# Delta rule: ScalarE's decays directly behind u, its DMA issues behind them, X's copy and reset in other chunks

## The edit

On ScalarE, `decays` stands directly behind `back_u`, and `fetch_d` and `send_m`, which issue four DMAs each, stand behind `decays`. X's copy (`turn_x`) moves from chunk 4, behind u, to chunk 5, between the decays of the state and u. X's reset (`fresh_x`) for a group moves from chunk 0 of the iteration of the group before to chunk 6 of the one before that, with one reset ahead of the loop. In `decays`, the wait for GpSimd's qg stands ahead of dq alone instead of ahead of dk.

```diff
@@ -1112,12 +1112,13 @@
             def decays(e):
 
                 before(act, mad, e)
-                before(act, qgd, e)
                 stand(act, argd, e + 1, act_stood)
                 for i in range(U):
                     last = A(dk[:, i, :], arg_p[:, i * C:(i + 1) * C], ACT.Exp,
                              bias=s.lnb[:, bass.ds(e, 1), i:i + 1].rearrange("p o u -> p (o u)"))
                 last.then_inc(dkd, 1)
+                if not (isinstance(e, int) and e <= 0):
+                    stand(act, qgd, e, act_stood)
                 A(dq[:, :, :].rearrange("p u c -> p (u c)"), arg_p[:, U * C:2 * U * C], ACT.Exp).then_inc(dqd, 1)
 
             def fresh_x(G):
@@ -1148,23 +1149,25 @@
             def iteration(g, head, par, c, back):
 
                 n = g * CB + c
+                early = back or g == -1
                 if back:
                     k_turned(n, g, c)
                     if 0 < c < CB - 1:
                         state_decays(n, g, c)
+                if early and c == 5:
+                    turn_x(g + 1)
+                if early and c == 6:
+                    fresh_x(g + 2)
+                if back:
                     back_u(n, head, g, c)
-                if (back or g == -1) and c == 5:
+                decays(n + LAG + 1)
+                if early and c == 5:
                     fetch_d(g + 1, not back)
-                if (back or g == -1) and c == 0:
+                if early and c == 0:
                     send_m(g + 1, not back, 1 - par)
-                if back or g == -1:
-                    if c == 0:
-                        fresh_x(g + 1)
-                    if c == 4:
-                        turn_x(g + 1)
-                decays(n + LAG + 1)
 
             act.wait_ge(ready0, 2)
+            fresh_x(0)
             for n in range(FIRST, 0):
                 iteration(n // CB, 0, n // CB % 2, n % CB, False)
             with act.Fori(0, H) as head:
```

## What the kernel has to compute

```python
def step(S, inp):
    q_t, k_t, v_t, b_g, b_beta = inp
    S = S * jnp.exp(b_g)[..., None, None]
    kv = jnp.einsum('mbhk,mbhkv->mbhv', k_t, S)
    dv = (v_t[None] - kv) * b_beta[..., None]
    S = S + k_t[..., :, None] * dv[..., None, :]
    o_t = jnp.einsum('mbhk,mbhkv->mbhv', q_t, S)
    return (S, o_t)
...
_, ys = jax.lax.scan(step, S0, (qt, kt, vt, gt, bt))
o = jnp.einsum('tmbhv,hm->bthv', ys, mode_w)
```

## Where the time went without the edit

| what | value |
| --- | --- |
| measured time, median of 3 | 3200.06 us |
| the profiled execution's own time | 3188.91 us |
| its span | 3187.1 us |
| TensorE matmuls busy | 2363.0 us (74%) |
| VectorE busy | 1797.6 us (56%) |
| GpSimd busy | 1497.0 us (47%) |
| ScalarE busy | 1280.6 us (40%) |
| mean granted TensorE clock | 0.903 |
| ScalarE, kt (L1093) | 256 times, mean 392 ns |
| ScalarE, dk (L1118) | 1088 times, mean 333 ns; idle before it 111.0 us |
| ScalarE, u (L1108) | 1024 times, mean 315 ns; idle before it 454.8 us, 403.9 of it for u2 (L1264) |
| GpSimd, qg (L1210) | 271 times, mean 729 ns; idle before it 537.1 us, 391.6 of it for dq (L1121) |

### Its profile

The page is one execution under the profiler, slowest core; times in us unless marked ns, Lnnn a source line. Parts: engine busy times, 40 slices in busy tenths (PEclk is TensorE's granted clock), DMA queues, the critical chain, the costliest instruction groups (busy, mean ns, idle before and its releaser), DMA issues. The chain is left out here.

```text
span 3187.1 us, 116570 instructions
## 1 busy us (share of the span) xinstructions
PE 2363.0 (74%) x42871; PEld 1855.7 (58%) x42871; DVE 1797.6 (56%) x4534; ACT 1280.6 (40%) x4539; POOL 1497.0 (47%) x1527
## 2 busy tenths in 40 slices
PE   4842688778788788788788788788312489799997
PEld 3311567666666667667667666667212378655554
DVE  5541566566566566566566566566566556533333
ACT  2641344444444444444444444444212246422221
POOL 0206777567667667667667667567100035300000
PEclk7975799999999999999999999899766799899999
DMA  1374333233233233233233333221100000000000
GB/s 45 140 197 99 70 64 81 56 64 81 56 64 81 55 68 77 55 68 78 55 64 82 55 68 77 55 45 38 21 0 0 15 1 0 21 10 20 10 20 13
DMA packets 565622, 172.52 MB, mean 54 GB/s; under 512 B 479392, under 2 KB 540480, under 8 KB 564544
## 3 DMA queue, kind: packets, MB, share of 16 engines
q1 hardware_dynamic: 425664, 156.43, 21.0%
q10 hardware_dynamic: 139392, 8.67, 3.5%
HBM read 107.83 MB, written 57.15 MB: 52 GB/s over the span
## 5 line engine op out<-in xcount | busy, mean ns | idle before, releaser
L1191 POOL TENSOR_TENSOR t<-qk,tab 128x512 f32<-128x512 f32 x544 | 679.7, 1271 | 7.8 <-DMA qk<-qk_d 7.8
L1210 POOL TENSOR_TENSOR qg<-kq,dq 128x256 f32<-128x256 f32 x271 | 197.5, 729 | 537.1 <-ACT dq L1121 391.6
L1108 ACT ACTIVATE u<-bank,modew 128x64 f32<-128x64 f32 x1024 | 238.1, 315 | 454.8 <-DVE u L1264 403.9
L927 PE MATMUL bank<-s,qt 64*64 64x64 f32 x8224 | 363.4, 225 | 53.0 <-issue 34.0
L1198 POOL TENSOR_TENSOR kq<-t 128x512 f32<-128x512 f32 x272 | 345.3, 1269 | 51.9 <-POOL t L1191 43.0
L1259 DVE TENSOR_TENSOR ma<-pair,dk 128x512 f32<-128x512 f32 x271 | 187.5, 692 | 309.0 <-PE pair L973 304.6
L927 PEld LDWEIGHTS bank<-s,qt 64*64 64x64 f32 x8224 | 311.7, 139 | 77.0 <-issue 74.3
L1118 ACT ACTIVATE dk<-bank,lnb 128x64 f32<-128x64 f32 x1088 | 256.8, 333 | 111.0 <-issue 61.7
L1268 DVE TENSOR_TENSOR s<-bank,dd 128x256 f32<-128x256 f32 x514 | 215.1, 418 | 88.8 <-PE bank L927 86.3
L973 PE MATMUL pair<-kq 64*64 64x128 f32 x4336 | 252.4, 298 | 13.1 <-ACT kt L1093 3.8
L1093 ACT ACTIVATE kt<-pair 128x256 f32<-128x256 f32 x256 | 100.3, 392 | 392.7 <-DVE bank L1244 315.6
(11 more groups left out here) (378 smaller groups left out, 5274.4 us busy)
## 6 DMA issues: line engine op xcount, KB each, us to landing
d_img<-xblk SPq DMA_DIRECT2D x33, 512.0 KB, 2.6
tab<-tab_d SPq DMA_DIRECT2D x128, 128.0 KB, 3.1
qk<-qk_d SPq DMA_DIRECT2D x128, 128.0 KB, 2.8
qk<-qk_d SPq DMA_DIRECT2D x256, 64.0 KB, 2.4
dd<-d_img SPq DMA_DIRECT2D x396, 32.0 KB, 2.5
tab_d<-proj_tab SPq DMA_DIRECT2D x32, 384.0 KB, 6.6
mblk<-m_img SPq DMA_DIRECT2D x33, 256.0 KB, 2.7
qk_d<-proj_qn SPq DMA_DIRECT2D x32, 256.0 KB, 2.0
```

The costliest lines, as they stand in the source:

```text
L927: last = mm(out[rows, i * C:(i + 1) * C], lhsT[rows, i, :], rhs[rows, i, :], start=True, stop=True)
L1108: last = A(u[:, i, :], w_p[:, i * C:(i + 1) * C], ACT.Copy, scale=s.modew[:, bass.ds(head, 1), i:i + 1].rearrange("p o u -> p (o u)"))
L1191: last = TTT(dst[:, :, :, :], qk[:, :, part, t].unsqueeze(2).broadcast_to([P, 2, U, C]), tab[:, part, :, t].unsqueeze(1).broadcast_to([P, ...
L1210: TTT(qg[:, slot, :, :], kq[:, RING + slot % 2, :, :], dq[:, :, :], ALU.mult).then_inc(qgd, 1)
```

## Timing with the edit

The edit saved 0.87% of the run time.

| | before | after |
| --- | --- | --- |
| measured time, median | 3201.8 us (3196.77 to 3207.43, 4 runs) | 3173.94 us (3171.15 to 3177.78, 4 runs) |
| ratio, 95% interval | | 0.9913 (0.9893 to 0.9934) |
| span of the profiled execution | 3187.1 us | 3169.3 us |
| last turn of k (kt), near the end of the delta rule | 2249.7 us | 2229.7 us |

The change makes the kernel about 28 us faster. The two profiled executions are 18 us apart, and the last kt is 20 us earlier, so all of the difference lies in the delta rule.

The account below looks back on a forecast made before the run. The prediction took the delta rule as a ring of short steps, bound by whichever wait ends last, with TensorE busiest. Its sum, 32 x (0.8 - 0.3) = 16 us saved, gave 3184 us, range 3150 to 3206.

Parts of the forecast that it names:

- The time and its direction: Whole kernel: 3184 us; faster by over 0.2% given 0.60, within 0.2% 0.22, slower 0.18.
- The wait behind X's copy: Chunk 4, delta rule: TensorE's wait for dq behind X's copy goes with decays directly behind u, 2.06 us a group.
- The give-back in chunk 6: k's turn behind ScalarE's DMA issues reaches the Gram matmuls at 1048.3, needed about 1046.8; 0.8 of 2.56 us is left.
- The copy's later end: X's copy ends near 1042.5 instead of 1040.89, so ScalarE's DMA issues start near 1045.6 and hold it until 1047.9.
- The M blocks: At a group's start they leave 1.4 us later, so VectorE, waiting for mblk, loses about 0.3 us a group.
- X's reset and the wait for qg: On ScalarE: moving X's reset and dq's wait was claimed to be worth nothing.

## Afterwards

### Why the prediction was right, and which of its terms were off

**What made the kernel faster.** In the delta rule TensorE waited 75.7 us, 59 times, for ScalarE's decays dq before it could write the next mask arguments, because X's copy (chunk 4) and four DMA issues (chunk 5) stood ahead of the decays on the in-order ScalarE. In the changed kernel that wait is 0. Two moves make it so, and neither does it alone: with X's copy moved alone, the kernel was 1.2% slower (3241.6 us against 3203.3 us), as the decays then stood behind DMA issues that waited for the later copy; with the DMA issues moved behind the decays alone, it took 3197.3 us, as the wait behind the copy stayed (58.7 us in 32 waits, one a group). Together they bring 0.87%. The copy need not change its chunk for this: left in chunk 4 but put behind the decays, with the DMA issues behind them too, it gave 3193.7 us where the kernel before took 3211.6 us on that chip.

**The time and its direction.** 3184 us were forecast, 16 us faster, with a range of 3150 to 3206 us; 3173.9 us were measured, 28 us faster, and 20 us faster on another chip (3181.6 us against 3201.9 us).

**The wait behind X's copy: right, a quarter less.** The forecast was that putting the decays ahead of the copy saves 2.06 us a group, a figure read from one group. Over 32 groups the step from chunk 4 to chunk 5 went from 8.23 to 6.69 us, 1.54 us.

**The give-back in chunk 6: right in kind.** The prediction said that k's turn would stand behind ScalarE's DMA issues and hold the Gram matmuls, and put the turn's end 1.5 us behind the need. One group of the changed kernel shows 1.58 us of it, and the matmuls' wait for k went from 3.8 to 39.9 us in all. With ScalarE's four issues given to SyncE, the wait was 8.0 us and the step from chunk 5 to 6 fell from 7.81 to 6.79 us, which shows these issues as the cause. (The kernel as a whole was slower so, 3184.2 us, as TensorE then waited 33.7 us for the blocks themselves.) The two steps from one k's turn to the next that this touches, chunk 4 to 5 and 5 to 6, are together 1.02 us shorter than before, where 0.8 us was forecast. The time from the copy's end to the DMA issues, for which 3.1 us were taken from the kernel before, was 3.8 us in one group of the changed kernel and 3.2 us in the median of all.

**The copy's later end as the cause of that: borne out in part.** The prediction blamed the later copy. With the copy back in chunk 4, behind the decays, the waits for k did fall, to 27.0 us, and the step from chunk 5 to 6 was 7.58 us instead of the 7.99 us of a kernel with the copy in chunk 5. Yet the two were as fast (3193.7 and 3195.4 us on one chip): the step from chunk 4 to 5 grew by 0.31 us, and idle time of TensorE that the profile puts down to nothing grew by 18 us.

**The M blocks: the wait right, its price wrong.** The prediction charged 0.3 us a group, 10 us, because mblk, VectorE's input that is sent through DRAM, would land late. VectorE did wait for it, 9.3 us in 8 waits instead of 2.4 us in 2, which is close to what was charged. But with the issues of M put back ahead of the decays the waits were 3.2 us and the time 3174.3 us, no different from 3173.9 us. The wait was not on the path, and no cost of it can be told. Leaving the term out moves the forecast to 3174 us, beside the measured time. That nearness is in part luck, since the next term was missing.

**What the sum lacked: TensorE's idle time with no releaser.** The step from chunk 6 to 7 grew by 0.39 us a group, 12 us, for which the prediction had no term. TensorE's idle time with no cause shown rose from 139.5 to 163.6 us; its part ahead of the output products was 41.5 us before and 65.2 us after, load and matmul rows together. Against it, the same matmuls were busy 14.2 us less, at a mean granted clock of 0.97 instead of 0.96; in a second profile of the changed kernel they were busy 1524.2 us, only 4.4 us less than before.

What the longer of these idle spells go with can be read from the trace's records of single DMA transfers. The page lists, beside the kernel's own DMAs, some that carry instructions, the most on one queue in transfers of 16 KB:

```profile
q8 instruction: 340, 5.57, 0.7%
```

They are taken here for TensorE's instructions, as it has 85742 of the program's 116571. In the delta rule of the changed kernel TensorE has 79 idle spells of over 0.7 us that the profile puts down to nothing, 116.9 us in all. Every one of them ended 1.2 to 2.1 us after such a transfer had ended; of the 28 spells of that length for which the profile names a cause, 2 did. In the kernel before there are 54 such spells, 81.9 us, all ending 1.2 to 2.3 us after such a transfer. In the step from chunk 6 to 7 they grew from 0.09 to 0.71 us a group. With the copy back in chunk 4 there were 105 of them, 149.4 us. So once TensorE is no longer held for ScalarE, it seems to come to the end of the instructions that it has, and waits for more. This is read from the traces; no kernel was run to test it.

**Nothing for X's reset and the wait for qg: right as far as can be told.** With both put back, the kernel took 3184.4 us where the changed kernel took 3181.6 us on the same chip, a difference inside the intervals, which leave room for some 10 us.

### What to carry to other kernels

On an in-order engine, put what the busiest engine waits for ahead of copies and DMA issues, and check every DMA issue for what it waits on itself: an issue that waits for a copy to reach DRAM holds all behind it (when it stood ahead of the decays, ScalarE did no other work for 4.66 us here, of which 1.99 us were the issuing). Moves that clear one queue may have to be made together: here one alone was worth -6 us, the other +38 us, and both -28 us. Count what stands behind the moved piece in the next iteration, too, since 36 of the 76 us won came back there. A wait for a buffer that is seen in a trace (9.3 us) need not be time on the path. And when the busiest engine idles with no cause named, set its idle spells beside the transfers that carry instructions.

### What the hardware showed unasked

TensorE's clock fell after some single idle spells of about 2 us. In a kernel in which SyncE issued all DMAs of the solved blocks, TensorE stood 2.55 us for a DMA. The stretches just before and just after (start:end | us, busy us of PE, PEld, DVE, ACT, POOL, granted clock, DMA share, GB/s):

```profile
1047.40:1050.90 3.50, 3.23 (x95) 2.67 (x90) 2.44 (x6) 2.78 (x11) 3.34 (x4) 1.00 0.49 51
1054.20:1057.20 3.00, 2.95 (x52) 2.85 (x54) 1.19 (x3) 0.26 (x1) 1.93 (x2) 0.50 0.62 61
```

The granted clock was 1.00 (2.4 GHz) before the spell and 0.50 (1.2 GHz) after it, and sixteen 64 x 64 matmuls took 1.12 us instead of 0.68 us. So such a wait costs its own length and then some 0.4 us for each group of sixteen that follows at the lower level. Not every such wait has this cost: the delta rule of the kernel before has 25 waits of 2.06 us, 12 of them with a fall by 2 us after their end, and after the one that ended at 1042.34 us the clock stayed at 1.00 up to 1050 us. The Trainium skill describes a gate that gives the full clock only to an active TensorE ("TensorE: Matmul & The Clock Gate", section "What's actually happening"), and the two rows agree with it: 0.50 behind the idle spell. The kernel after has such stretches without a wait for data by DMA, behind an idle spell that the profile puts down to nothing (an instruction transfer had ended at 1165.26 us):

```profile
1166.75 1.07 PE L927 MATMUL bank<-s,qt 64*64 64x64 f32 x16 [1.71 <-issue]
...
1168.81 1.01 PE L927 MATMUL bank<-dd,ma 64*64 64x64 f32 x14
```

The granted clock was 1.00 from 1162.6 to 1165.0 us and 0.52 from 1166.7 to 1169.7 us. The step from chunk 6 to 7 in that group took 9.2 us, against 7.17 us on average.
